# Criss-cross attention: the mixed tile with each row group's columns outside its rows

### What is the reference?

```python
def _cc_attention(q, k, v):
    sv = jnp.einsum('bhwc,bgwc->bhwg', q, k)          # scores down the column
    sv = jnp.where(eye, NEG_INF, sv)
    sh = jnp.einsum('bhwc,bhuc->bhwu', q, k)          # scores along the row
    a = jax.nn.softmax(jnp.concatenate([sv, sh], axis=-1), axis=-1)
    av, ah = (a[..., :H], a[..., H:H + W])
    yv = jnp.einsum('bhwg,bgwc->bhwc', av, v)
    yh = jnp.einsum('bhwu,bhuc->bhwc', ah, v)
    return yv + yh
q = jnp.einsum('bhwc,cd->bhwd', x, Wq) + bq           # C = 512, c = 64
k = jnp.einsum('bhwc,cd->bhwd', x, Wk) + bk
v = jnp.einsum('bhwc,cd->bhwd', x, Wv) + bv
y = _cc_attention(q, k, v) * gamma
return y + x
```

### What was edited?

`mixed` is laid out as channel block, row group, column, row in the group; before it was channel block, row, column. So a column's copy out of PSUM writes, for each block and group, four neighbouring words, where it wrote single words 96 words apart. The four PSUM banks of a row group become one tensor, and one operation adds all four (1,536 words a partition) where two added two each (768 words): it reads the banks in the order block, column, row, so from word to word it goes to the next bank. The semaphore `row_added` counts one a group where it counted two. The tiles that stage C derives from `mixed` are in the new order as well, and so is the residual x, which is loaded from a second copy `xs` of the input in that order; the output is stored in it and put back on the host. Queues, sizes of transfers and the matmuls stay.

```diff
-    mixed = Place(nc, SBUF_BASE, kq_at).tensor("mixed", [P, KC, H, W])
+    mixed = Place(nc, SBUF_BASE, kq_at).tensor("mixed", [P, KC, GR, W, R])
...
-    banks = [ctx.enter_context(nc.psum_tensor(f"banks{i}", [P, 2, 512], FP32)) for i in range(4)]
-    bank = [banks[i // 2][:, i % 2, :] for i in range(8)]
+    banks = [ctx.enter_context(nc.psum_tensor(f"banks{i}", [P, 2, 512], FP32)) for i in range(2)]
+    row_banks = ctx.enter_context(nc.psum_tensor("row_banks", [P, R, 512], FP32))
+    bank = [banks[i // 2][:, i % 2, :] if i < 4 else row_banks[:, i - 4, :] for i in range(8)]
...
     def mixed_col(i, s):
-        return mixed[:, :, :, i * S + s]
+        return mixed[:, :, :, i * S + s, :]
     def mixed_bank(s):
-        return bank[B_Z[s]][:, 0:KC * H].rearrange("c (k h) -> c k h", k=KC)
+        return bank[B_Z[s]][:, 0:KC * H].rearrange("c (k g r) -> c k g r", k=KC, r=R)
...
     def part(p, half, side):
-        rows = slice((2 * p + side) * R, (2 * p + side + 1) * R)
-        return mixed[:, half * KH:(half + 1) * KH, rows, :].rearrange("c k r w -> c k (r w)")
+        return mixed[:, half * KH:(half + 1) * KH, 2 * p + side, :, :].rearrange("c k w r -> c k (w r)")
...
-            sp.dma_start(xo(p, b), x_half(xt, p, b)).then_inc(xo_loaded[b], 16)
+            sp.dma_start(xo(p, b), x_half(xs, p, b)).then_inc(xo_loaded[b], 16)
...
         def mix_rows(g):
-                pe.wait_ge(row_added, 2 * g)
+                pe.wait_ge(row_added, g)
...
         def turn_p_rows(g):      # the transpose of group g's weights, into row bank 0
-                pe.wait_ge(row_added, 2 * (g - 1) + 1)
+                pe.wait_ge(row_added, g)
...
-        def add_part(g, h, at):
-            for r in (2 * h, 2 * h + 1):
+        def add_part(g, at):
+            for r in range(R):
                 dve.wait_ge(row_mixed[r], g + 1)
-            rows = mixed[:, :, g * R + 2 * h:g * R + 2 * h + 2, at].rearrange("c k r w -> c r k w")
-            return nc.vector.tensor_tensor(rows, banks[2 + h][:, :, 0:KC * W].rearrange("c r (k w) -> c r k w", k=KC)[:, :, :, at],
-                                           rows, ALU.add)
+            sums = mixed[:, :, g, at, :]
+            return nc.vector.tensor_tensor(sums, row_banks[:, :, 0:KC * W].rearrange("c r (k w) -> c k w r", k=KC)[:, :, at, :], sums, ALU.add)
...
-            for h in range(R // 2):
-                add_part(g, h, slice(W - S if g == 0 else 0, W)).then_inc(row_added, 1)
+            add_part(g, slice(W - S if g == 0 else 0, W)).then_inc(row_added, 1)
```

More of the change, by code:

```diff
@@ L57, in tensor, with criss_cross_attention @@
         return t
-def criss_cross_attention(nc, x, xt, w_kq_in, b_kq, w_v_in, b_v, gamma, out):
+def criss_cross_attention(nc, x, xt, xs, w_kq_in, b_kq, w_v_in, b_v, gamma, out):
     H, W, C = x.shape
@@ L155, in criss_cross_attention @@
     t1 = d.tensor("t1", [P, KH, TOK])
-    mixed_lo = [nc.alloc_sbuf_tensor_at(f"mixed_lo{half}", [P, KH, H, W], FP32R, offset=SBUF_BASE + half * 4 * KH * H * W) for half in range(2)]
+    mixed_lo = [nc.alloc_sbuf_tensor_at(f"mixed_lo{half}", [P, KH, GR, W, R], FP32R, offset=SBUF_BASE + half * 4 * KH * H * W) for half in range(2)]
     low = Place(nc, LOW_BASE, SBUF_BASE)
@@ L319, in part @@
     def part(p, half, side):
-        rows = slice((2 * p + side) * R, (2 * p + side + 1) * R)
-        return mixed[:, half * KH:(half + 1) * KH, rows, :].rearrange("c k r w -> c k (r w)")
+        return mixed[:, half * KH:(half + 1) * KH, 2 * p + side, :, :].rearrange("c k w r -> c k (w r)")
     def part_lo(p, half, side):
-        rows = slice((2 * p + side) * R, (2 * p + side + 1) * R)
-        return mixed_lo[half][:, :, rows, :].rearrange("c k r w -> c k (r w)")
+        return mixed_lo[half][:, :, 2 * p + side, :, :].rearrange("c k w r -> c k (w r)")
     def operand(p, q):
@@ L356, in xo @@
             return xo_first[b][:, :, :]
-        return mixed[:, b, 2 * (p - 1) * R:2 * p * R, :].rearrange("c (g r) w -> c g (r w)", g=2)
+        return mixed[:, b, 2 * (p - 1):2 * p, :, :].rearrange("c g w r -> c g (w r)")
     def x_half(t, p, b):
@@ L954, in split_high_half @@
             if q in (0, 1):
-                act.wait_ge(row_added, 4 * p + 2)
+                act.wait_ge(row_added, 2 * p + 1)
             elif q == 5:
-                act.wait_ge(row_added, 4 * p + 4)
+                act.wait_ge(row_added, 2 * p + 2)
             else:
@@ L1157, in add_first_rows @@
                     dve.wait_ge(col_kept[s], GC - 1)
-                for h in range(R // 2):
-                    add_part(0, h, slice(0, W - S))
+                add_part(0, slice(0, W - S))
         pipeline(GC, [(-1, add_first_rows), (-1, keep_last_col), (0, turn_factor_back), (3, within(sum_chunk, GC - 1, GC)),
@@ L1204, in make_t1 @@
         def make_t1(p):
-            dve.wait_ge(row_added, 4 * (p + 1))
+            dve.wait_ge(row_added, 2 * (p + 1))
             if p >= 1:
@@ L1276 @@
     turned = x.reshape(cores, GR, TOK, KC, P).transpose(0, 1, 4, 3, 2)
-    in_maps = [{"x": x[i], "xt": np.ascontiguousarray(turned[i]), **shared} for i in range(cores)]
+    by_column = x.reshape(cores, GR, R, W, KC, P).transpose(0, 1, 5, 4, 3, 2).reshape(turned.shape)
+    in_maps = [{"x": x[i], "xt": np.ascontiguousarray(turned[i]), "xs": np.ascontiguousarray(by_column[i]), **shared}
+               for i in range(cores)]
     nc = bass.Bass("TRN2", target_bir_lowering=False, dynamic_dma_scratch_size=DMA_SCRATCH)
     args = [nc.dram_tensor(name, in_maps[0][name].shape, FP32, kind="ExternalInput").ap()
-            for name in ("x", "xt", "w_kq", "b_kq", "w_v", "b_v", "gamma")]
+            for name in ("x", "xt", "xs", "w_kq", "b_kq", "w_v", "b_v", "gamma")]
     out = nc.dram_tensor("out", (GR, P, KC, TOK), FP32, kind="ExternalOutput").ap()
@@ L1285 @@
     outs = np.stack([results[i]["out"] for i in range(cores)])
-    return np.ascontiguousarray(outs.transpose(0, 1, 4, 3, 2)).reshape(cores, H, W, C)
+    outs = outs.reshape(cores, GR, P, KC, W, R).transpose(0, 1, 5, 4, 3, 2)
+    return np.ascontiguousarray(outs).reshape(cores, H, W, C)
```

### What did one profiled run look like?

One profiled execution on the slowest core, in us unless ns is written; L12 is line 12 of the kernel. 1 busy time (PEld: TensorE's weight loads), 2 busy tenths in 40 slices (PEclk: granted clock), 3 DMA queues, 4 the chain that ended last, 5 costly groups with the idle time before them and its releaser, 6 DMA issues.

```text
span 470.4 us, 16598 instructions; the slowest of 8 cores (462.2 to 470.4 us)
## 1 busy us (share of the span) xinstructions
PE 449.7 (96%) x5762; PEld 412.6 (88%) x5762; DVE 371.4 (79%) x553; ACT 290.2 (62%) x764; POOL 153.4 (33%) x161
## 2 busy tenths in 40 slices
PE   8999999899989998899999999999999999899996
PEld 4799999578978886789999999999999999899985
DVE  3899999677858876569888878797878888768885
ACT  4589997879969998455535354436354363526361
POOL 6444443964425440214313131313223131313030
PEclk9999999999989998999999999999999999989999
DMA  7999996768856779776979887979888797858262
GB/s 206 313 310 328 303 282 224 159 160 200 211 151 195 220 198 233 187 232 180 261 191 282 167 299 171 294 177 281 196 254 237 220 261 192 261 128 275 62 227 102
DMA packets 40256, 103.84 MB, mean 221 GB/s; under 512 B 6384, under 2 KB 12272, under 8 KB 40176
## 3 DMA queue, kind: packets, MB, share of 16 engines
q1 hardware_dynamic: 40176, 102.79, 77.7%
HBM read 80.35 MB, written 22.41 MB: 218 GB/s over the span
## 4 chain that ended last, share of the span: by engine, by line
PE 90%; issue 4%; DVE 3%; POOL 2%; ACT 0%; DVEq 0%; ACTq 0%; POOLq 0%
PE banks L737 15%; PE banks L724 15%; PE banks L824 14%; PE banks L831 12%; PE banks L825 12%; PE banks L638 4%; PE banks L631 4%; PE banks L614 4%; PE banks L634 4%; PE banks L649 3%; PE banks L619 2%; PE banks L667 2%; POOL k_cols L566 1%; POOL q_cols L565 1%; DVE mixed L1201 1%
## 5 line engine op out<-in xcount | busy, mean ns | idle before, releaser
L824 PE MATMUL banks<-op_hi,w_hi 128*128 128x384 f32 x336 | 118.5, 353 | 2.4 <-DVE mixed L1201 1.5
L825 PE MATMUL banks<-op_hi,w_lo 128*128 128x384 f32 x336 | 114.1, 340 | 0.0
L962 ACT CAST op_hi<-mixed 128x768 fp32r<-128x768 f32 x72 | 60.1, 836 | 69.3 <-PE banks L831 65.6
L724 PE MATMUL banks<-pt_cols,xc 128*64 128x96 f32 x1536 | 76.6, 256 | 8.0 <-issue 6.3
L724 PEld LDWEIGHTS banks<-pt_cols,xc 128*64 128x64 f32 x1536 | 69.0, 143 | 14.1 <-issue 10.1
L737 PEld LDWEIGHTS banks<-pt_rows,xr 32*128 32x128 f32 x2304 | 66.8, 187 | 8.3 <-issue 8.3
L737 PE MATMUL banks<-pt_rows,xr 32*128 32x96 f32 x2304 | 70.8, 273 | 2.1 <-issue 1.6
L824 PEld LDWEIGHTS banks<-op_hi,w_hi 128*128 128x128 f32 x336 | 63.3, 188 | 6.7 <-issue 4.5
L1201 DVE TENSOR_TENSOR mixed<-banks,mixed 128x768 f32<-128x768 f32 x54 | 51.5, 954 | 17.5 <-PE banks L831 17.5
L825 PEld LDWEIGHTS banks<-op_hi,w_lo 128*128 128x128 f32 x336 | 63.6, 189 | 0.0
L590 POOL TENSOR_TENSOR e_in<-e_in,factor_t 96x384 f32<-96x384 f32 x24 | 22.0, 917 | 123.1 <-DMA e_in<-row_exps 110.7
(11 more groups left out here) (86 smaller groups left out, 818.7 us busy)
## 6 DMA issues: line engine op xcount, KB each, us to landing
xc<-x SPq DMA_DIRECT2D x96, 192.0 KB, 4.0
xr<-x SPq DMA_DIRECT2D x96, 192.0 KB, 4.1
xa<-xt SPq DMA_DIRECT2D x22, 768.0 KB, 10.8
mixed<-xt SPq DMA_DIRECT2D x33, 384.0 KB, 6.0
out<-mixed SPq DMA_DIRECT2D x32, 384.0 KB, 5.4
xo<-xt SPq DMA_DIRECT2D x15, 384.0 KB, 5.4
out<-xo SPq DMA_DIRECT2D x15, 384.0 KB, 3.9
row_exps<-e_rows SPq DMA_DIRECT2D x24, 144.0 KB, 4.2
```

Of the source, the lines that this page charges most:

```text
L724: last = nc.tensor.matmul(bank[B_Z[s]][at:at + MIX_COLS, k * H:(k + 1) * H], xc[n % XC][:, k * P + at:k * P + at + MIX_COLS], pt_cols[i % ...
L824: nc.tensor.matmul(y, w_hi[weight][:, k, cols], hi[:, k, :], start=first and k == 0, stop=False, skip_group_check=True)
L825: nc.tensor.matmul(y, w_lo[weight][:, k, cols], hi[:, k, :], start=False, stop=False, skip_group_check=True)
L962: nc.scalar.copy(op_hi[n % HI][:, :, :], operand(p, q)).then_inc(op_hi_made, 1)
```

### How long did it take before?

| | before |
|---|---|
| median of 3 runs | 468.64 us (468.25 to 470.75) |
| profiled execution, its own time | 472.18 us |
| its span on the slowest core | 470.4 us |
| PE busy | 449.7 us (96%) |
| DVE busy | 371.4 us (79%) |
| ACT busy | 290.2 us (62%) |
| POOL busy | 153.4 us (33%) |
| share of PE in the chain that ended last | 90% |

### What happened to the run time?

Slower: a run takes 0.67% more time than it did.

| | before | after |
|---|---|---|
| median of 20 runs | 468.86 us | 471.7 us |
| ratio after / before | | 1.0067 (95%: 1.0051 to 1.0084) |
| profiled execution, its own time | 472.18 us | 472.43 us |
| its span on the slowest core | 470.4 us | 470.7 us |
| PE busy | 449.7 us | 448.1 us |

In some executions the cores of a die show a lower granted clock and the time is some per cent longer (one of the 20 after the change took 511.46 us); ratios and intervals leave such executions out. The 0.67% is some 3.1 us. The two profiled executions are almost equally long, because the one of before happened to be 3.3 us above its median. So the two pages can't show the loss by their spans; it has to be read stage by stage and over all eight cores.

A forecast was written before the change was run, and what follows sets the result against it. TensorE was taken to set the pace in both stages touched. From 468.6 us, 1 us came off for the column copies and 0.2 us at the turn to stage C, none in stage C: 467.4 us, range 464.5 to 471.5 us.

The forecast's parts named there:

- Step 1: Column copies between 97 and 203 us: ScalarE's 844 ns fall to 520 to 600 ns, giving ScalarE back some 18 us.
- Step 2: On the path, VectorE's 2.8 us of column copies shrink by 1 us; the turn to stage C saves perhaps 0.2 us.
- Step 3: Stage C: merging two adds (1.82 us) saves perhaps 0.1 us, but VectorE waits for TensorE afterwards; no gain on the path.
- Step 4: Stage C: half-speed leaping read, add 3.4 us, transpose waits 1.2 us in 22 groups, about 490 us; slower overall: chance 0.21.

### Why was the prediction wrong?

It forecast 467.4 us, 1.2 us below the kernel before. The measured median was 471.7 us beside 468.86 us, slower by 0.67%, just outside the range (464.5 to 471.5 us).

**The main cause.** Adding a row group by one operation keeps all four of its PSUM banks until the end, and that makes the kernel slower by about 0.8%. The next transpose, which lands in one of these banks, is released 5.0 us behind the start of the mix instead of 4.0. Where the layout was changed and the two adds were kept, the kernel took 0.9985 of the time before (0.9954 to 1.0016). Where the layout was kept and the adds were merged, it took 1.0105 (1.0061 to 1.0149). Two separate adds that were made to wait and to release as the single one does gave 1.0086 (1.0048 to 1.0124), beside 1.0098 for the changed kernel on the same chip. So it is the hand-over that costs, and not the operation.

The cost has two parts, read from the traces. TensorE's pair of row groups takes 21.85 us instead of 21.77 us, and one pair takes 0.4 us more: 10 x 0.08 + 0.4 = 1.2 us. And TensorE waits for its own instructions between 403 and 421 us: the tenth pair took 24.7 us as the mean over the cores, against 22.4 us with the new layout and two adds, that is 2.3 us more. The waits themselves are less than half of this, 1.3 us a core against 0.3. Behind some of them the granted clock of TensorE stood at 0.50 (its 1.2 GHz level) for 3.4 or 6.8 us, on three cores of the changed kernel and on none with the new layout and two adds; on one core 14 matmuls fitted into 4 us there, and 24 into the next 4. With 1.7 us at this level as the mean over the cores, that is by estimate another 0.8 us a core. The two parts make 3.5 us, beside some 3.8 us between the two measured ratios. They are means over the cores, where the measured time is that of the slowest, so the two figures agree in size and no better.

**Step 1, the column copies shrink: right, and more than said.** I forecast 520 to 600 ns for a copy by ScalarE that took 844 ns. Runs of four words took 471 ns on ScalarE and 557 ns on VectorE. ScalarE got back 64 x 0.373 = 24 us, not 18. The Trainium skill, in "SBUF — State Buffer", names 16-byte lines with a penalty where each access goes to a new one, and this trace agrees with it: 4-byte writes 384 bytes apart took 844 ns, 16-byte runs 471.

**Step 2, the faster copies gain 1.2 us on the path: not refuted, and not shown.** With the new layout and two adds the time fell by 0.15%, or 0.7 us, and the interval reaches from a gain of 2.2 us to a loss of 0.8 us. The column stage itself gained more: its last product ended 2.1 us sooner on average over the kernels with the new layout (195.5 against 197.6 us). Not all of that reached the end, and one place where it was lost is the first pair of row groups. There TensorE waited for its instructions on some cores, and the pair took 20.3 us on average with the new layout, 19.4 us with the old.

**Step 3, "gain on the path: none" in stage C: this is the step that failed.** I took the add's duration for all that matters about it. Its duration did fall, from 1.82 to 1.76 us. But I read the slack behind it from the end of the pair of adds, as 0.3 us, and held that slack to be enough. In the trace it was 0.18 us: the adds ended at 341.27 us and the transpose began at 341.45. Two things were missing. The four waits ahead of the single add made it start 0.14 us later (3.23 instead of 3.09 us behind the start of the mix). And the transpose had been released by the first of the two adds, at about 4.0 us, and is now released by the end of the whole, at 5.0 us, a moment before TensorE comes to it at 5.1. A release that had a microsecond in hand got 0.1 us. The diff shows it: the transpose waited for `2 * (g - 1) + 1` adds, an odd number, which is the first half.

**Step 4, the rival: the right place by the wrong mechanism.** I put the loss on the transpose's wait, but only for an add that reads at half speed, and priced it at 490 us (its own terms, 22 groups of 1.2 us on top of 467.4, add up to 494). The add with the read that leaps across four banks took 1,758 ns; the one that runs along the row took 1,758 ns as well. "Advanced Engine Details and Errata" of the Trainium skill (section "Memory Cachelines") names 8-byte lines for PSUM and asks for neighbouring pairs for the sake of matmuls. For VectorE's read of float32 in this kernel nothing of that kind showed.

**How 1 us of release became 2 us of stall.** TensorE's program comes by DMA in packets of 16 KB, 49 of them in the span, through the same engines as the data. Count TensorE's instructions, semaphore instructions among them: the stall stands behind number 11,707, which is due 7.5 us behind number 11,455; that one is in the mix of the group before. With two adds and an early release the packet that it needs began 3.7 to 6.2 us behind number 11,455 (near 1 us on three of 32 cores). With a late release it began 5.8 to 8.0 us behind it on 37 of 48 cores. Its transfer took 0.9 to 2.1 us (median 1.2), and TensorE went on 1.2 to 1.6 us behind its end, so by estimate one that begins later than some 5 us comes too late.

The queue issues a residual load of 384 KB some 2.4 us behind number 11,455. The early release lies ahead of that moment (the first add ends at 1.6 us), the late one behind it (2.6 us). Moving that one load in the queue behind the transpose, in the changed kernel, brought the packet back to 5.1 us, took the stall away there on all cores but one (5 before) and gave 1.0048 (1.0017 to 1.0078) of the kernel before. By this interval the gain in time over the changed kernel (1.0067, and 1.0098 on another chip) is not shown, and it isn't this place's alone, as the waits in the first pair went too (7.7 us in sum over the cores, then none). The same move in the kernel before did nothing (1.0003). That fits a request for the packet which TensorE's sequencer makes only when it is past the transpose's wait, and which then stands behind the data. The traces support the second half of this: from 0.2 to 1.5 us behind the start of the packet, the loads and stores of data moved 4 to 141 KB on the five stalled cores of the changed kernel, and 208 to 316 KB on every core with the new layout and two adds. The late packet came when the data had almost run dry, the early one in the midst of it. The request itself is not in the trace, so its moment is argued, while the order's effect on the packet and on the stall is shown. The Trainium skill, in "Runtime: NRT & Kernel Launch", section "Instruction fetch mechanics", says that each sequencer fetches its next 16 KiB block over a DMA queue of its own, at a cost that is "mostly hidden". The trace agrees with the size and has the packets on a queue of their own kind (queue 8, "instruction"), but in this place the cost was not hidden: 2.01 us on core 1.

**What stays open.** With the transpose alone released late, the traces show the stalls (tenth pair 24.45 us), but the time had too few comparable runs. Why some cores have the waits in the first pair and others don't was not looked into; with the new layout and two adds they are there too (four cores, 7.2 us in sum), so they don't make the loss. The 0.35 us by which one add of the sixth period began later (3.58 instead of 3.23 us behind its mix, in the kernels with one add and four waits) was not explained.

### What carries over to other kernels?

Merging two operations into one saves an overhead of a few hundredths of a microsecond, and it moves every release that the first of them gave to the end of the whole. So read who waited for the first half, and how far ahead of its need it was released, before counting the saving. Where the engine that sets the pace also burns through its program quickly, a slack of 0.1 us may not be one: in this kernel the loads of instructions came among the data, and a release that slipped behind a large load cost more than the slip. Look at the granted clock behind such a wait as well, since the time at the lower level belongs to its price. A gap with "issue" in the middle of a run of like matmuls, with the DMA queues nearly empty but for an instruction packet, is how that looks in a profile.

### What did the runs show of the hardware?

- VectorE's add of 1,536 float32 words out of four PSUM banks took 1,758 ns, whether neighbouring words lay 4 bytes or a bank apart. Adds of 768 words took 951 ns each with one bank after the other and 953 ns when the read went back and forth between two.
- Copies of 384 words from PSUM to SBUF took 844 ns (ScalarE) and 862 ns (VectorE) with single words 384 bytes apart, and 471 and 557 ns with runs of four words.
- With four semaphore waits ahead of it the single add began 3.23 us behind the start of the mix, with one wait 3.15 us: by estimate 0.03 us a wait. With two waits, for the first two rows only, an add began at 3.09 us.
- TensorE waited 0.5 to 4.1 us where 32-row matmuls of 96 columns follow each other (96 of them, with their 96 weight loads, in 2.93 us) and 1.15 MB of data loads (four of 192 KB and one of 384 KB) had been issued ahead of the 16 KB packet of instructions. Each of these waits ended 1.2 to 1.6 us behind the end of the packet.
- Behind a wait of 2.01 us in a mix TensorE's granted clock stood at 0.50 (1.2 GHz) for 6.8 us; behind waits of 1.90 and 2.18 us at the same place on two other cores it stayed at 1.00 (2.4 GHz). The matmuls of the products (128 rows by 384 columns) began 320 ns apart at the lower level and 175 ns apart at the higher.
